# The last layer's cross-attention as a pipeline of 128-token slots, with split scores, a fused exponential and the residual in DRAM

### Which function is being tuned?

```python
def _cross_attention(x, enc, pad_mask, ln_w, ln_b, Wq, Wk, Wv, Wo):
    b, Lq, _ = x.shape                     # 16, 512; D = 512, N_HEADS = 8
    Lk = enc.shape[1]                      # 77
    dh = D // N_HEADS                      # 64
    resid = x
    xn = _ln(x, ln_w, ln_b)
    q = (xn @ Wq).reshape(b, Lq, N_HEADS, dh)
    k = (enc @ Wk).reshape(b, Lk, N_HEADS, dh)
    v = (enc @ Wv).reshape(b, Lk, N_HEADS, dh)
    scores = jnp.einsum('bqhd,bkhd->bhqk', q, k) * np.float32(1.0 / np.sqrt(dh))
    scores = jnp.where(pad_mask[:, None, None, :], jnp.float32(-1000000000.0), scores)
    p = jax.nn.softmax(scores, axis=-1)
    ctx = jnp.einsum('bhqk,bkhd->bqhd', p, v).reshape(b, Lq, D)
    return resid + ctx @ Wo
```

### What does the change do?

`layer1` is written anew as a pipeline over 64 slots, one for each tile of 128 tokens; each engine does one tile of every stage per slot, and the stages lie a fixed number of slots apart. The queries, normalised tokens, contexts, keys and values have a buffer for each of two rows, and each stage has one PSUM bank (the scores and the transposed probabilities two each). The scores of a head are a matmul of its own on 64 rows of the array, with 77 columns and no padding; the two heads of a pair use the lower and the upper 64 rows. The maximum is negated and goes into the exponential as its bias, one exponential per head, which also returns the sum. h is stored to DRAM once and loaded again two slots ahead of its projection; the normalisation moves from VectorE to ScalarE. The weights of the queries are loaded once, not twice.

```diff
+    SLOTS = rows * TQ
+    NORM, TURN, QUERY, SCORE, SPREAD, VALUE, PROJECT = 4, 5, 9, 13, 15, 19, 24
+    END = SLOTS + PROJECT + 1
+    IR, HR, NR, SR, LR = 3, 6, 2, 3, 3
...
-        h = [sb(f"h{n}", [P, TQ, D]) for n in range(4)]
-        qt = sb("qt", [P, KT, S])
-        kd, km = sb("kd", [P, KT, 2 * C]), sb("km", [P, KT, 2 * C])
-        sc = sb("sc", [P, TQ, H1, C])
+        h = sb("h", [P, HR, D])
+        xn = sb("xn", [P, NR, D])
+        xt = [sb(f"x{n}", [P, 2, KT, S], F32R) for n in "hl"]
+        qt = sb("qt", [P, 2, KT, S])
+        kt, km = sb("kt", [P, KT, C]), sb("km", [P, 2, KT, C])
+        v = sb("v", [C, 2, D])
+        sc = sb("sc", [P, SR, 2, KT, C])
+        mx, sm, rs = sb("mx", [P, SR, 2, KT]), sb("sm", [P, SR, 2, KT]), sb("rs", [P, SR, 2, KT])
+        pt = sb("pt", [C, 2, 2, KT, S])
+        cs = [sb(f"c{n}", [P, 2, KT, S], F32R) for n in "hl"]
+        rest, ot = sb("rest", [P, LR, D]), sb("ot", [P, LR, D])
...
+        XN, QU, SC, PT, VA, OU = 0, 1, 2, 4, 6, 7
...
-        LAGS = {"L": 0, "A": 1, "M": 1, "K": 2, "W": 2, "V": 2, "T": 3, "B": 3, "O": 4}
-        ORDER = "OATTBOOTTWATAOOWWWWTLWWTATWWTTAOOKAMOOTAABBABBWWWWWBBBBV"
...
-            def weigh(b, q):
-                w.wait_ge(q_ready, b)
-                w.wait_ge(keys_kept, b)
-                w.wait_ge(biased, b, q - 1)
-                for m in range(KT):
-                    last = e.matmul(ps[:, 2 + m // 2, (m % 2) * 2 * C:(m % 2 + 1) * 2 * C], qt[:, m, q * P:(q + 1) * P], km[:, m, :], start=True, stop=True)
-                last.then_inc(scored.sem, 1)
...
+            def score(i):
+                b, q = divmod(i, TQ)
+                w.wait_ge(q_ready, last(b))
+                w.wait_ge(keys_kept, b)
+                w.wait_ge(biased, i - 1)
                 for m in range(KT):
                     for j in range(2):
+                        part = slice(j * HD1, (j + 1) * HD1)
+                        done = e.matmul(ps[:, SC + j, m * C:(m + 1) * C], qt[part, b % 2, m, q * P:(q + 1) * P], km[part, b % 2, m, :], start=True, stop=True)
+                done.then_inc(scored.sem, 1)
...
+            def turn(i):
+                w.wait_ge(eye_loaded)
+                w.wait_ge(normed, i)
+                w.wait_ge(xt_low, i - 1)
+                for k in range(KT):
+                    done = e.transpose(ps[:, XN, k * P:(k + 1) * P], xn[:, i % NR, k * P:(k + 1) * P], eye[:])
+                done.then_inc(turned.sem, 1)
+
+            def query(i):
+                b, m = divmod(i, KT)
+                w.wait_ge(xt_low, last(b))
+                w.wait_ge(wq_low, KT - 1)
+                w.wait_ge(qb_ready)
+                w.wait_ge(q_ready, i - 1)
+                for k in range(KT):
+                    done = mm3(e, ps[:, QU, :], [w_[:, k, m * P:(m + 1) * P] for w_ in wq], [x_[:, b % 2, k, :] for x_ in xt], k == 0, k == KT - 1)
+                done.then_inc(q_summed.sem, 1)
+
+            def value(i):
+                b, m = divmod(i, KT)
+                w.wait_ge(values_loaded[b % 2], b // 2)
+                w.wait_ge(p_ready, 2 * last(b) + 1)
+                w.wait_ge(c_low, i - 1)
+                for j in range(2):
+                    n = 2 * m + j
+                    done = e.matmul(ps[j * HD1:(j + 1) * HD1, VA, :], v[:, b % 2, n * HD1:(n + 1) * HD1], pt[:, b % 2, j, m, :], start=True, stop=True)
+                done.then_inc(valued.sem, 1)
+
+            def project(i):
+                b, q = divmod(i, TQ)
+                w.wait_ge(c_low, last(b))
+                w.wait_ge(wo_low, KT - 1)
+                w.wait_ge(out_ready, i - 1)
+                for k in range(KT):
+                    done = mm3(e, ps[:, OU, :], [c_[:, b % 2, k, q * P:(q + 1) * P] for c_ in cs], [w_[:, k, :] for w_ in wo], k == 0, k == KT - 1)
+                done.then_inc(projected.sem, 1)
+
+            for t in range(END):
+                if 0 <= t - SCORE < SLOTS:
+                    score(t - SCORE)
+                if 0 <= t - SPREAD < SLOTS:
+                    spread_weights(t - SPREAD)
+                if 0 <= t - TURN < SLOTS:
+                    turn(t - TURN)
+                if 0 <= t - VALUE < SLOTS:
+                    value(t - VALUE)
+                if 0 <= t - QUERY < SLOTS:
+                    query(t - QUERY)
+                if 0 <= t - PROJECT < SLOTS:
+                    project(t - PROJECT)
...
-            def carry(b, n):
-                for q in range(TQ):
-                    w.wait_ge(wo_low)
-                    if n > 1:
-                        w.wait_ge(h_moved[n - 1], b, q)
-                    else:
-                        w.wait_ge(h_ready, b, q)
-                    if n < 3:
-                        w.wait_ge(h_moved[n + 1], b - 1, q)
-                    else:
-                        w.wait_ge(out_ready, b - 1, q)
-                    e.activation(h[n][:, q, :], h[n - 1][:, q, :], ACT.Copy).then_inc(h_moved[n].sem, 1)
...
+                if 0 <= t - SPREAD < SLOTS:
+                    i = t - SPREAD
+                    b, q = divmod(i, TQ)
+                    for j in range(2):
+                        w.wait_ge(p_turned, 2 * i + j)
+                        w.wait_ge(valued, last(b - 2))
+                        e.activation(pt[:, b % 2, j, :, q * P:(q + 1) * P], ps[0:C, PT + j, :].rearrange("c (m t) -> c m t", m=KT), ACT.Copy).then_inc(p_ready.sem, 1)
+                if 0 <= t - SCORE < SLOTS:
+                    i = t - SCORE
+                    w.wait_ge(negated, i)
+                    w.wait_ge(inverse, i - SR)
+                    for j in range(2):
+                        for m in range(KT):
+                            done = e.activation(sc[:, i % SR, j, m, :], sc[:, i % SR, j, m, :], ACT.Exp, bias=mx[:, i % SR, j, m:m + 1],
+                                                accum_out=sm[:, i % SR, j, m:m + 1])
+                    done.then_inc(exped.sem, 1)
...
+                    w.wait_ge(shift_ready, b)
+                    w.wait_ge(turned, i - NR)
+                    e.activation(xn[:, i % NR, :], h[:, i % HR, :], ACT.Identity, bias=shift[:, q:q + 1], scale=rstd[:, q:q + 1]).then_inc(normed.sem, 1)
...
+                if 0 <= t - PROJECT - 1 < SLOTS:
+                    i = t - PROJECT - 1
+                    w.wait_ge(projected, i)
+                    w.wait_ge(rest_loaded[i % LR], i // LR)
+                    w.wait_ge(stored[i % LR], i // LR - 1)
+                    e.tensor_tensor(ot[:, i % LR, :], ps[:, OU, :], rest[:, i % LR, :], ALU.add).then_inc(out_ready.sem, 1)
+                if 0 <= t - SCORE < SLOTS:
+                    i = t - SCORE
+                    r = i % SR
+                    w.wait_ge(scored, i)
+                    w.wait_ge(neg_ready)
+                    w.wait_ge(p_turned, 2 * (i - SR) + 1)
+                    e.tensor_tensor(sc[:, r, :, :, :], ps[:, SC:SC + 2, 0:KT * C].rearrange("p a (m c) -> p a m c", m=KT),
+                                    neg[:].unsqueeze(1).unsqueeze(1).broadcast_to([P, 2, KT, C]), ALU.add).then_inc(biased.sem, 1)
+                    w.wait_ge(biased, i)
+                    w.wait_ge(exped, i - SR)
+                    e.tensor_reduce(mx[:, r, :, :], sc[:, r, :, :, :], AX_X, ALU.max).then_inc(maxed.sem, 1)
+                    w.wait_ge(maxed, i)
+                    e.tensor_scalar(mx[:, r, :, :], mx[:, r, :, :], -1.0, None, ALU.mult).then_inc(negated.sem, 1)
...
-                e.tensor_reduce(mx[:, q, :], sc[:, q, :, :], AX_X, ALU.max).then_inc(maxed.sem, 1)
-                w.wait_ge(maxed, b, q)
-                e.tensor_tensor(sc[:, q, :, :], sc[:, q, :, :], mx[:, q, :].unsqueeze(2).broadcast_to([P, H1, C]), ALU.subtract).then_inc(shifted.sem, 1)
...
-                e.tensor_reduce(sm[:, q, :], sc[:, q, :, :], AX_X, ALU.add).then_inc(totalled.sem, 1)
-                w.wait_ge(totalled, b, q)
-                w.wait_ge(weighted, b - 1, q)
-                e.reciprocal(rs[:, q, :], sm[:, q, :]).then_inc(inverse.sem, 1)
...
+                    e.reciprocal(rs[:, i % SR, :, :], sm[:, i % SR, :, :]).then_inc(inverse.sem, 1)
+                if 0 <= t - VALUE < SLOTS:
+                    i = t - VALUE
+                    b, m = divmod(i, KT)
+                    w.wait_ge(c_high, i)
+                    e.tensor_tensor(cs[1][:, b % 2, m, :], ps[:, VA, :], cs[0][:, b % 2, m, :].bitcast(F32), ALU.subtract).then_inc(c_low.sem, 1)
...
+            load_squares(0)
+            for i in range(IR):
+                load(i)
+            for k in range(KT):
+                e.dma_start(raw["wq"][:, k, :], wide(a["Wq1"])[:, k, :]).then_inc(wq_loaded[k].sem, 16)
...
-                e.dma_start(o_in[:], scratch["o"][b]).then_inc(o_loaded.sem, 16)
-                e.dma_start(y_in[:], scratch["y"][b]).then_inc(y_loaded.sem, 16)
...
+                if t < SLOTS:
+                    b, q = divmod(t, TQ)
+                    w.wait_ge(h_ready, t)
```

(232 more changed lines are left out.)

272 lines of the change are left out of this document (66 added, 206 removed).

### What did one profiled run look like?

How to read it: one execution, slowest core, us unless ns; L and a number is a source line. 1 busy time by engine, 2 the same in 40 slices (tenths; PEclk the granted TensorE clock), 3 DMA queues, 4 the chain that set the end, 5 groups by cost and what they waited for, 6 DMA issues and landing times. The chain is left out here.

```text
span 3770.5 us, 47191 instructions
## 1 busy us (share of the span) xinstructions
PE 3387.3 (90%) x17224; PEld 2429.4 (64%) x17224; DVE 2664.0 (71%) x4808; ACT 1368.8 (36%) x2403; POOL 1328.9 (35%) x1168
## 2 busy tenths in 40 slices
PE   8798988898279999999999999999999968998998
PEld 7655555555166676667766776677667736776776
DVE  2289999999566776677666766676668638878884
ACT  2244444454222323232223222332223215545544
POOL 0055555555333443235333532353335311111111
PEclk9899999999689999999999999999999979999999
DMA  4412222221200000000000000000000022222221
GB/s 137 143 59 81 71 77 71 81 81 65 98 18 23 12 18 18 23 12 17 18 23 15 15 18 23 15 15 18 23 15 15 12 97 84 77 103 80 77 77 45
DMA packets 133928, 185.40 MB, mean 49 GB/s; under 512 B 73137, under 2 KB 73777, under 8 KB 127041
## 3 DMA queue, kind: packets, MB, share of 16 engines
q1 hardware_dynamic: 128144, 181.57, 14.5%
q10 hardware_dynamic: 5552, 0.82, 0.1%
HBM read 119.33 MB, written 63.01 MB: 48 GB/s over the span
## 5 line engine op out<-in xcount | busy, mean ns | idle before, releaser
L91 PE MATMUL mb_ps<-mb_yh,mb_wih 128*128 128x512 f32 x1216 | 508.5, 418 | 5.2 <-ACT mb_g L1011 3.8
L93 PE MATMUL mb_ps<-mb_yh,mb_wil 128*128 128x512 f32 x1216 | 482.1, 396 | 0.0
L92 PE MATMUL mb_ps<-mb_yl,mb_wih 128*128 128x512 f32 x1216 | 481.1, 396 | 0.0
L1076 DVE SCALAR_TENSOR_TENSOR mb_cv<-mb_ps,mb_cw,mb_cv 128x511 f32<-128x511 f32 (+2 forms) x480 | 358.9, 748 | 163.1 <-ACT mb_cv L1026 106.7
L959 PE MATMUL mb_ps<-mb_wo,mb_u 128*128 128x512 f32 x1024 | 452.9, 596 | 3.2 <-POOL mb_u L1248 3.2
L1160 DVE TENSOR_TENSOR_SCAN mb_lm<-mb_ps,mb_eyes 128x512 f32<-128x512 f32 x256 | 300.3, 1209 | 208.5 <-PE mb_ps L904 204.4
L1236 POOL TENSOR_TENSOR mb_xw<-mb_xp,mb_lm 128x192 f32<-128x192 f32 x256 | 131.9, 515 | 835.5 <-DVE mb_xp L1165 835.5
L959 PEld LDWEIGHTS mb_ps<-mb_wo,mb_u 128*128 128x128 f32 x1024 | 193.8, 191 | 224.1 <-issue 216.5
L1240 POOL TENSOR_TENSOR mb_gm<-mb_lm,mb_g 128x512 f32<-128x512 f32 x256 | 330.0, 1289 | 0.0
L91 PE MATMUL l_ps<-l_woh,l_ch 128*128 128x512 f32 x512 | 225.6, 441 | 68.2 <-DVE l_cl L1682 33.9
L1248 POOL TENSOR_TENSOR mb_u<-mb_yw,mb_sz 128x512 f32<-128x512 f32 x128 | 167.3, 1307 | 310.0 <-DVE mb_yw L1198 310.0
(11 more groups left out here) (233 smaller groups left out, 7321.7 us busy)
## 6 DMA issues: line engine op xcount, KB each, us to landing
l_x_in<-in_xT SPq DMA_DIRECT2D x16, 1024.0 KB, 6.5
l_xb<-in_x SPq DMA_DIRECT2D x16, 1024.0 KB, 5.5
scratch_y<-l_y SPq DMA_DIRECT2D x16, 1024.0 KB, 3.9
mb_y<-scratch_y SPq DMA_DIRECT2D x64, 256.0 KB, 3.4
scratch_o<-mb_o SPq DMA_DIRECT2D x64, 256.0 KB, 2.3
l_o_in<-scratch_o SPq DMA_DIRECT2D x16, 1024.0 KB, 5.2
l_y_in<-scratch_y SPq DMA_DIRECT2D x16, 1024.0 KB, 7.3
out<-l_ot SPq DMA_DIRECT2D x64, 256.0 KB, 2.0
```

The costliest lines, as they stand in the source:

```text
L91: e.matmul(out, w[0], x[0], start=start, stop=False)
L92: e.matmul(out, w[0], x[1], start=False, stop=False)
L93: return e.matmul(out, w[1], x[0], start=False, stop=stop)
L1076: e.scalar_tensor_tensor(out=cv[:, ring, n:S], in0=ps[:, bank, 0:S - n], scalar=cw[:, j, k:k + 1], in1=cv[:, ring, n:S], op0=ALU.mult, op1 ...
```

### How long did it take before?

| | before |
|---|---|
| median of 3 executions | 3787.03 us (3784.43 to 3788.87) |
| the profiled execution, its own time | 3772.34 us |
| its span | 3770.5 us |
| TensorE (PE) busy | 3387.3 us, 90% |
| VectorE (DVE) busy | 2664.0 us, 71% |
| ScalarE (ACT) busy | 1368.8 us, 36% |
| GpSimd (POOL) busy | 1328.9 us, 35% |
| TensorE clock granted, mean | 0.952 |
| `layer1`: first DMA issued at, end | 3065 us, 3770.5 us |

### What happened to the run time?

The kernel now needs 1.6% more time.

| | before | after |
|---|---|---|
| median | 3787.95 us (3784.43 to 3799.91, 4 runs) | 3851.30 us (3844.95 to 3857.03, 4 runs) |
| ratio, with 95% interval | | 1.0161 (1.0133 to 1.0189) |
| span of the profiled execution | 3770.5 us | 3850.9 us |
| `layer1`, from its first load to the end | 705.4 us | 774.8 us |
| PE busy | 3387.3 us, 90% | 3438.4 us, 89% |

The forecast was 3722 us. `layer1` alone accounts for 69 us (774.8 - 705.4).

A forecast was written before the change was run, and what follows sets the result against it. TensorE was taken to bound layer1's steady part. From 3787 us, 67 us of waiting was subtracted, 10 us of remaining waits added and 8 us for the scores subtracted: 3722 us, range 3685 to 3765.

The forecast's parts named there:

- producer and consumer now lie a slot or more apart: In layer1's new pipeline, TensorE stops waiting: up to 67 us gained, less some 10 us of waits that stay.
- The chain rival: In layer1, single banks and in-order queues make slots 10.6 us instead of 9.1, about 3815 us; chance of slower 0.07.
- The steady row without the wait: In layer1's steady part, a 40.5 us row holds about 36.3 us of full-clock work; the difference over 16 is 67 us.
- 67 - 10 + 8: Gain in layer1: up to 67 us of TensorE waiting, less 10 us of waits that stay, plus 8 us from scores.
- Scores in two row groups: In layer1's scores, overlap costs nothing or gives up to 20 us; exposed loads cost up to 70; 8 us gain taken.
- Exponentials on ScalarE: In layer1, eight per tile at 0.35 us with accumulator read, 2.8 us a tile; ScalarE about 6.5 of 9.1 us, off path.
- Filling and draining: At layer1's start and end: stays at about 60 us, the new pipeline having nine slots before its first query.

### Why was the prediction wrong?

It said 3722 us, faster by 66 us; the kernel became slower by 63 us.

**The main cause, a load issued too late.** The forecast took it that every producer lies a slot or more ahead of its consumer, so that TensorE would have some 10 us of waits left in the whole layer. One pair was not so: the next row's keys are loaded in the last slot before their scores, behind the store of that slot's h and four other transfers; they must then land, and GpSimd must mask them, before TensorE can begin. TensorE stood still 5.2 to 6.0 us in each of the ten rows in the full pipeline, 58 us together, and longer (8.2 and 7.3 us) in two rows while it filled. The last three rows had no such wait: by then no h was left to build, and nothing held SyncE's queue back. The step that failed is "producer and consumer now lie a slot or more apart": the list of offsets at the head of the function names only the stages of the computing engines; the two loads per row have their offset in SyncE's loop, and the masking on GpSimd asks for the keys a slot before SyncE issues them. In place of a slot or more the runs showed a load issued 0.4 us before TensorE was ready for what it brings. With the key load alone issued three slots earlier the kernel took 3742.4 us in place of 3851.3, a ratio to before of 0.9899 (0.9881 to 0.9916) in place of 1.0161 (1.0133 to 1.0189).

**The wait also took the clock.** After each of these pauses the granted clock fell, 0.58 over the next 5.7 us in one row, where the levels are 1.0 (2.4 GHz) and 0.5 (1.2 GHz). Four successive scores in the timeline of the changed kernel (start, length, and in brackets the idle time before), the first of them behind the wait:

```profile
3519.62 1.99 PE L1377 MATMUL l_ps<-l_km,l_qt 64*128 64x77 f32 x16 [5.88 <-issue]
3533.54 1.12 PE L1377 MATMUL l_ps<-l_km,l_qt 64*128 64x77 f32 x16
3542.86 1.12 PE L1377 MATMUL l_ps<-l_km,l_qt 64*128 64x77 f32 x16
3552.17 1.12 PE L1377 MATMUL l_ps<-l_km,l_qt 64*128 64x77 f32 x16
```

The slot behind the wait takes 13.9 us, the next ones 9.3. Over the ten rows such slots took 11.1 to 14.1 us, 36 us more than ten slots of 9.32. With the 58 us of waiting that is 94 of the 101.5 us by which the layer became shorter (774.8 to 673.3 us) when the keys came in time. The two rows in the filling add some 10: the fourth row's scores start 15.5 us sooner after the first ones, and 5.2 of that are the first of the ten waits. Some 3 us of short waits, which appear with the keys in time, come off. The forecast had no term for the clock. The Trainium skill, TensorE: Matmul & The Clock Gate, "HAM oscillation — how this bites in real kernels", describes a clock that falls back to the lower level in DMA waits; the trace agrees, with 1.99 us for the 16 score matmuls behind the wait and 1.12 us elsewhere.

**The chain rival.** The strongest way to the other side was a slot of 10.6 us in place of 9.1, tied through matmul, maximum, eight exponentials and reciprocal, ending at 3815 us. The sign came out, the mechanism did not: with the keys in time a slot takes 9.32 us with TensorE busy 99% of the time (297.7 of 300 us), so that no chain through the other engines paces it. In the changed kernel too, the slots that don't border on a wait take 9.32 us.

**The steady row without the wait.** Forecast: 36.3 us of work, some 0.6 of waiting and 0.5 less for the scores, 36.4 in all; measured, with the keys in time, 37.6 us, 37.3 of them busy. The row of before was read as 40.5 us by counting matmul records, of which some are missing; the chain of waits of before gives 164.2 us for four rows, 41.05 each:

```profile
3310.76 1.08 ACT l_pt L1518 x2
...
3352.22 1.08 ACT l_pt L1518 x2
...
3393.67 1.08 ACT l_pt L1518 x2
...
3433.54 1.08 ACT l_pt L1518 x2
```

(The fifth is at 3474.97.) So the pipeline saves 3.5 us a row, 56 us in all with the scores in it, where the forecast had 65 (67 - 10 + 8). Two errors cancel in part, which is luck: the row of before was 0.5 us longer than it was read, and the new row 1.2 us longer than forecast. Some 0.7 us of that lies in the transposes, 5.9 us a row to the start of the next instruction where it was 5.1; what makes them slower stays open.

**Scores in two row groups.** Forecast: no cost if the groups overlap, up to 70 us if every weight load is exposed, a gain of 8 us taken. Measured over the layer: TensorE is busy with the scores for 72.5 us with the keys in time, 84.9 before. (With the keys late it is 82.1, as the tiles behind a wait ran at the lower clock.) First the four score tiles of one row of before, at full clock (start, length, idle before), then the group of all scores with the keys in time (busy us, mean ns, idle before):

```profile
3397.67 1.32 PE L1397 MATMUL l_ps<-l_km,l_qt 128*128 128x154 f32 x8
3399.88 1.32 PE L1397 MATMUL l_ps<-l_km,l_qt 128*128 128x154 f32 x8 [0.89 <-DVE l_sc L1642]
3402.99 1.32 PE L1397 MATMUL l_ps<-l_km,l_qt 128*128 128x154 f32 x8
3409.32 1.21 PE L1397 MATMUL l_ps<-l_km,l_qt 128*128 128x154 f32 x8
```

```profile
L1377 PE MATMUL l_ps<-l_km,l_qt 64*128 64x77 f32 x1024 | 72.5, 282 | 10.6 <-ACT l_qt L1508 10.6
```

That is 5.17 us a row before and four times 1.12, or 4.48, now: 0.7 us a row, 11 in all. This step held. In the trace the records of two matmuls start 6 ns apart, such a pair every 105 ns, where the records of 154 columns started every 130 ns; so the two groups overlap in part. What holds a pair at 105 ns these runs don't tell; the weight loads start in the same pairs.

**Exponentials on ScalarE.** Forecast: 0.35 us for an exponential of 77 columns with its read, 2.8 us a tile, off the path. Measured: 0.344 us and 2.85 us. This step held.

**Filling and draining.** Forecast: about 60 us, as before. By subtraction, the layer without sixteen steady rows: 705.4 - 16 x 41.05 = 49 us before and 673.3 - 16 x 37.57 = 72 us with the keys in time. The step "stay at about 60 us" was mis-sized by 23 us. The first scores start 57.6 us after the first load instead of 53.0, and behind the last scores there are 57.9 us instead of 35.2: each tile now leaves 11 slots after its scores. That is why even the kernel with the keys in time gains 1.0%, not the 1.7% that was forecast for this one: 56 - 23 = 33 us (the layer's spans differ by 32), 32 short of the 65, of which 23 are this step and 9 the steady rows.

**The kept load of the values.** A second late thing in SyncE's queue, which stands still for 21 us in each row until a buffer is free, looks just as bad in the trace. Moved three slots later by itself it left the kernel at 3841.7 us (ratio to before 1.0154, 1.0135 to 1.0174), and together with the earlier keys it gave 3740.3 us, 2 us from the earlier keys alone. With three slots of loads ahead the layer doesn't feel it.

**h through DRAM.** The forecast put the new traffic at nothing, without a reason. It does not make the wait, but it lengthens it: in one run without it (the residual left out, the keys still late) the key load landed in 4.3 us instead of 5.3, TensorE waited 4.0 us instead of 5.8 and `layer1` took 744.8 us instead of 774.8. The Trainium skill, DMA: Bandwidth & Descriptors, "Anatomy of one DMA — SWDGE (gpsimd) path", puts a transfer that GpSimd issues at about 2.0 us plus its bytes at 436 GB/s; by that sum the 154 KB of this load, which SyncE issues, are an estimate of 2.4 us. The median landing was 5.3 us in this kernel, and 4.3 us without the traffic of h, so here the measured numbers decide.

### What carries over to other kernels?

In a pipeline of slots, list every producer by the slot and the place in its queue at which it is issued, the loads too, and compare it with the slot in which its first user asks. A load that is needed once a row is easy to miss beside those of every slot. An engine off the path that waits 24 us for a DMA (here GpSimd, busy a third of the span) is worth following forward: whoever waits for it may be shown with no cause, as "issue". And a pause of the bound engine costs more than its length where the clock falls with it: here 94 us for 58 us of pauses.

### What did the runs show of the hardware?

- The clock after a pause of about 5.8 us: the slots behind ten such pauses took 11.1 to 14.1 us for the same work that takes 9.32 us at full clock. So such a pause cost between 1.8 and 4.8 us beyond its length, 36 us for the ten. With the pauses at 3.9 to 4.8 us (the traffic of h left out) the slots behind took 11.4 to 13.9 us, 29 us for the ten.
- With no pause above a microsecond the granted clock was 1.00 for 500 us (3200 to 3700 us, keys in time); in the kernel before, with pauses of 2 us in each row, it was 0.97 over 300 us of the same layer.
- An exponential of 128x77 with its accumulator read took 0.344 us in a run of eight (353 and 193 ns in the records, which overlap), against the 0.72 us of one exponential over 128x616 before: 2.85 us a tile in place of 0.72 on ScalarE, for one VectorE pass of 0.80 us and one of 0.78 saved and one of 0.17 (the negation) added.
- Two heads in the two row groups (64 rows each, 77 columns, float32) overlap in part: their records start in pairs, one pair every 105 ns, where one record of 154 columns on all 128 rows took 130 ns. Two heads side by side in the columns (the values, 64 columns of output each, 512 columns streamed) overlap fully: a pair of records every 0.42 us, where single records of 512 plain float32 columns in the Mamba2 block start every 0.43 us.
